# A transformer block on one core: modulation per channel, gates through memory, two heads a slot, block transposes of the output, loops written out

**Profile.** One profiled execution on the slowest core, in us unless ns is written; L12 is line 12 of the kernel. 1 busy time (PEld: TensorE's weight loads), 2 busy tenths in 40 slices (PEclk: granted clock), 3 DMA queues, 4 the chain that ended last, 5 costly groups with the idle time before them and its releaser, 6 DMA issues.

```text
span 213.6 us, 4153 instructions
## 1 busy us (share of the span) xinstructions
PE 165.1 (77%) x1496; PEld 93.5 (44%) x1496; DVE 136.2 (64%) x317; ACT 107.6 (50%) x157; POOL 81.4 (38%) x104
## 2 busy tenths in 40 slices
PE   0730171659997987997987999978955999999983
PEld 0100131314444444433544445433423688888773
DVE  1279489448288496369588497496659496846302
ACT  2000022076995884577695887977980421423230
POOL 8005905727146064029046040170192747070000
PEclk9999999999999997589999999999995799999998
DMA  5966994000000000000000000000000000101101
GB/s 99 293 170 176 386 389 134 0 0 0 5 0 3 0 3 0 0 0 0 0 0 0 2 3 0 3 2 3 0 0 0 3 0 3 57 0 58 55 0 55
DMA packets 4559, 10.15 MB, mean 48 GB/s; under 512 B 826, under 2 KB 3090, under 8 KB 4432
## 3 DMA queue, kind: packets, MB, share of 16 engines
q1 hardware_dynamic: 4206, 9.89, 14.8%
q10 hardware_dynamic: 336, 0.05, 0.1%
HBM read 8.72 MB, written 1.22 MB: 46 GB/s over the span
## 4 chain that ended last, share of the span: by engine, by line
PE 46%; DVE 21%; issue 12%; ACT 9%; DMA 6%; POOL 4%; DVEq 1%; ACTq 0%; SPq 0%
PE ps_o L1196 9%; PE ps_s L1183 7%; PE ps_o L1073 7%; PE ps_x L1100 4%; PE ps_x L999 4%; ACT pTs L541 4%; PE ps_s L1058 3%; PE ps_x L992 3%; PE ps_s L976 3%; DMA pTs<-in_w_mod 3%; DVE qst L739 2%; DVE xT L700 2%; PE ps_x L1171 2%; POOL z2s L458 2%; DMA mbc<-mod_rows 2%
## 5 line engine op out<-in xcount | busy, mean ns | idle before, releaser
L541 ACT ACTIVATE pTs<-ps_s,escale 128x1024 f32<-128x1024 f32 x64 | 69.6, 1114 | 26.9 <-PE ps_s L1058 26.6
L1073 PE MATMUL ps_o<-pTs,v 128*32 128x256 f32 x512 | 42.8, 417 | 5.4 <-ACT pTs L541 4.8
L596 ACT ACTIVATE late<-ps_s 120x512 f32<-120x512 f32 (+1 forms) x20 | 11.9, 596 | 27.2 <-PE ps_s L1183 27.2
L383 POOL COPY v<-raw 128x288 f32<-128x288 f32 x8 | 4.3, 542 | 54.8 <-PE ps_o L1073 40.3
L1058 PE MATMUL ps_s<-qT,kT 32*128 32x256 f16 x256 | 23.8, 287 | 0.4 <-ACT pTs L541 0.4
L1196 PE MATMUL ps_o<-w_sb,late 120*128 120x144 f32 (+1 forms) x160 | 20.8, 287 | 0.7 <-ACT late L596 0.7
L1196 PEld LDWEIGHTS ps_o<-w_sb,late 120*128 120x128 f32 (+1 forms) x160 | 19.9, 190 | 1.2 <-ACT late L596 1.2
L1073 PEld LDWEIGHTS ps_o<-pTs,v 128*32 128x32 f32 x512 | 11.2, 112 | 20.4 <-issue 9.5
L1183 PE MATMUL ps_s<-late,w1s 110*120 110x512 f16 (+1 forms) x80 | 19.5, 397 | 0.0
L992 PE MATMUL ps_x<-wq,xT 110*128 110x432 f16 x64 | 17.3, 427 | 1.6 <-issue 0.8
L548 ACT ACTIVATE oT<-ps_o 128x256 f32<-128x256 f32 x32 | 12.3, 385 | 12.2 <-PE ps_o L1073 12.1
(11 more groups left out here) (110 smaller groups left out, 282.5 us busy)
## 6 DMA issues: line engine op xcount, KB each, us to landing
mbc<-mod_rows SPq DMA_DIRECT2D x8, 576.0 KB, 8.5
xall<-in_x SPq DMA_DIRECT2D x1, 1152.0 KB, 8.8
late<-in_w SPq DMA_DIRECT2D x1, 990.0 KB
out<-late SPq DMA_DIRECT2D x3, 288.0 KB, 2.2
z2s<-in_w_qkv SPq DMA_DIRECT2D x1, 742.5 KB
pTs<-in_w_mod SPq DMA_DIRECT2D x1, 486.0 KB
w_sb<-in_w SPq DMA_DIRECT2D x1, 337.5 KB
out<-late SPq DMA_DIRECT2D x2, 144.0 KB, 1.8
```

The source lines that it names most:

```text
L541: nc.scalar.activation(pT[u % NP].rearrange("p g n -> p (g n)"), ps_s[:, 2 * (u % 2):2 * (u % 2) + 2, :].rearrange("p a n -> p (a n)"), AC ...
L596: nc.scalar.activation(hT[k % 2][0:FW[f], f, :], ps_s[0:FW[f], (NF * k + f) % 4, :], ACT.Gelu_apprx_tanh, scale=UNSCALE).then_inc(gelued, 1)
L1073: mm = nc.tensor.matmul(ps_o[SLOT * g:SLOT * (g + 1), j % 2, 0:N], v[par][:, i, h, :], pT[u % NP][:, g, :], start=(i == 0), stop=(i == I - 1))
```

**Starting point.**

| quantity | value |
| --- | --- |
| profiled execution, its own time | 215.8 us |
| its span | 213.6 us |
| PE (TensorE) busy | 165.1 us, 77% |
| DVE (VectorE) busy | 136.2 us, 64% |
| ACT (ScalarE) busy | 107.6 us, 50% |
| POOL (GpSimd) busy | 81.4 us, 38% |
| the 64 exponentials | 69.6 us, 1114 ns each |
| moved by DMA | 10.15 MB |
| mean granted TensorE clock | 0.957 of full speed |

**Task.**

```python
mod = swish(c) @ w_mod + b_mod
sh_msa, sc_msa, g_msa, sh_mlp, sc_mlp, g_mlp = split(mod, 6, axis=1)
xn = _ln(x) * (1 + sc_msa[:, None, :]) + sh_msa[:, None, :]
q, k, v = heads(xn @ w_qkv + b_qkv)
q = _ln(q, g_q); k = _ln(k, g_k)
attn = softmax(einsum('bhqd,bhkd->bhqk', q, k) * HD ** (-0.5))
o = einsum('bhqk,bhkd->bhqd', attn, v) @ w_proj + b_proj
x = x + g_msa[:, None, :] * o
xn2 = _ln(x) * (1 + sc_mlp[:, None, :]) + sh_mlp[:, None, :]
x = x + g_mlp[:, None, :] * (gelu(xn2 @ w1 + b1) @ w2 + b2)
```

**Patch.** Mean and deviation are applied to x as before, but the result z stays float32; TensorE transposes it, and the scale of each channel is then a scalar per partition (`a1`, `a2`), applied as the high part is read out of PSUM by ScalarE and the low part by VectorE. The shifts become rows added to the bias of the qkv and hidden products, so the 144 channels are split into 128 and 16, the latter in three copies with the bias rows. Only three gates for each batch (36 KB before, 13.5 KB now) go through memory; the gate of the attention is multiplied into `w_proj` by GpSimd. Values of two heads share a slot of 32 rows, and the output is read by VectorE with block transposes, before and after it is divided by the denominators. The loops of the batches are written out, loads are cut into pieces, and the MLP's input is prepared without stacking. The functions with the core of it, first the new ones:

```diff
+            def transpose_z(b, S):          # TensorE
+                pe.wait_ge(S.pool.sem, S.pool.after(b, "zc"))
+                if is_later(b, S):
+                    pe.wait_ge(S.lo.sem, S.lo.after(b - 1, "l3"))
+                    if b >= 3:
+                        pe.wait_ge(post.sem, post.after(b - 3, "oT"))
+                for i in range(I):
+                    nc.tensor.transpose(z_bank(b)[:, i * P:(i + 1) * P], z[:, i, 0:P], id32[:])
+                    tr = nc.tensor.transpose(z_bank(b)[0:R3, N + i * P:N + (i + 1) * P], z[:, i, P:], id32[:])
+                tr.then_inc(S.zpe.sem, 1)
+            def shift_rows(b):              # TensorE, the first batch
+                for i in range(I):
+                    nc.tensor.matmul(ps_x[:, i, 0:QKV], sh1[:, b:b + 1].broadcast_to([P, P]), wq_f[:, 0, :], start=True, stop=False)
+                    nc.tensor.matmul(ps_x[:, i, 0:QKV], sh13[:, b:b + 1].broadcast_to([BROW + 1, P]), wq_f[0:BROW + 1, 1, :],
+                                     start=False, stop=False)
+            def z_high(b, S):               # ScalarE
...
+                nc.scalar.activation(zhi[:], z_bank(b)[:, 0:N], ACT.Copy, scale=a1[:, ds(b, 1)]).then_inc(S.hi.sem, 1)
+                nc.scalar.activation(z3[0:R3, :], z_bank(b)[0:R3, N:2 * N], ACT.Copy, scale=a13[:, ds(b, 1)]).then_inc(S.hi.sem, 1)
+            def z_low(b, S):                # VectorE
...
+                nc.vector.scalar_tensor_tensor(zlo[:], z_bank(b)[:, 0:N], a1[:, ds(b, 1)], zhi[:], ALU.mult, ALU.subtract
+                                               ).then_inc(S.lo.sem, 1)
...
+            def gated_weights(n):           # GpSimd
...
+                nc.gpsimd.tensor_tensor(wpg[n % 2][:], wp[:], gates[:, n:n + 1, 0:H].broadcast_to([P, 2, H]), ALU.mult
+                                        ).then_inc(gated, 1)
+            def heads_out(n):               # VectorE
...
+                nc.vector.transpose(oS[:], ps_o[:, n % 2, :]).then_inc(post.sem, 1)
+            def channels(n):
...
+                nc.vector.transpose(oc[:], oN[:].rearrange("p t s -> p (t s)")).then_inc(post.sem, 1)
+            def residual(n):
+                dve.wait_ge(proj_pe, n + 1)
+                nc.vector.tensor_tensor(xall[:, n, :], xall[:, n, :], ps_o[:, n % 2, 0:I * H], ALU.add).then_inc(post.sem, 1)
...
             def iteration(n):               # VectorE; every call is under the conditions on n
+                    heads_out(n - 1)
                     sums(n + 1, prep)
-                    stack(n + 2, prep)
+                    normalise(n - 1)
                     norm_qk(n + 1, prep)
-                    normalise(n - 1)
                     split_k(n + 1, prep)
+                    channels(n - 1)
+                    z_low(n + 2, prep)
                     split_q(n + 1, prep)
-                    xT_out(n + 2, prep)
-                    channels(n - 1)
-                    k_out(n + 1, prep, 1 - par)
+                    k_out(n + 1, prep, (n + 1) % 2)
+                    residual(n - 1)
-                    q_out(n + 1, prep, 1 - par)
+                    q_out(n + 1, prep, (n + 1) % 2)
-                    projected(n - 1)
-                    residual(n - 1)
             def iteration(n):               # TensorE, the second half of a batch
                 values(n, 3)
+                if n:
+                    if n + 2 < B:
+                        pe.wait_ge(prep.lo.sem, prep.lo.after(n + 2, "l3"))
+                    project(n - 1)
                 scores(n, 5)
                     transpose_k(n + 1, prep)
                 values(n, 4)
-                    transpose_q(n + 1, prep)
                 scores(n, 6)
-                    project(n - 1)
+                    transpose_q(n + 1, prep)
                 values(n, 5)
                 scores(n, 7)
                 scores(n + 1, 0)
-                    pe.wait_ge(gated, n)
                     pe.wait_ge(prep.dve.sem, prep.dve.after(n + 1, "qT"))
                     make_qkv(n + 2, prep)
                 values(n, 6)
...
+            values(B - 1, 7)
+            pe.wait_ge(w1_rows, 16 * (2 * B + 1))
+            pe.wait_ge(exped, B * U)
+            hidden(0)
+            project(B - 1)
+            transpose_z2(1)
```

More of the change, by code:

```diff
@@ L35 @@
 EPS = 1e-6
-JG = 4
 SLOT = 32
+HALF = 16
 NC = 4
@@ L43 @@
 NF = 5
-FW = [FT, FT, FT, FT, MLP - 4 * FT]
+CB = H - P
+R3 = 3 * CB
+ZW = P + R3
+BROW = 64
+KQ = BROW + 2
+BROW2 = 96
+KM = BROW2 + 2
 U = 8
+NP = 3
 XS, WS = 2.0 ** 4, 2.0 ** 8
+UNIT = XS * WS
+ONE = 2.0 ** 8
 QS = 2.0 ** 12
-UNSCALE = 1.0 / (XS * WS)
 SAFE_BOUND = 60.0
 HALF_STEP = -0.5
-MODS = 8
-A1, A2, B1, B2, GA, GM, GAB, GMB = range(MODS)
+SH_A, SC_A, G_A, SH_M, SC_M, G_M = range(6)
+NB = B // 2
+T = 2 * I
+EARLY = (NB - 1) * T
+FL = NF - 1
+LW = MLP - FL * P
 class Steps:
@@ L123, in build @@
         flag = sb("flag", [P, 1], I32)
[L124 to L129, removed]
+        wq_f = sb("wq_f", [P, 2, QKV])
+        wq_m = sb("wq_m", [P, 2, 2 * NH])
+        wq_hi = sb("wq_hi", [P, QKV], F16)
+        wq_lo = sb("wq_lo", [P, QKV], F16)
+        wq_t = sb("wq_t", [R3, QKV], F16)
+        wq_3 = sb("wq_3", [KQ, B, QKV], F16)
+        bq = sb("bq", [B, 2, QKV], F16)
+        w1_f = sb("w1_f", [P, 2, MLP])
+        w1_hi = sb("w1_hi", [P, MLP], F16)
+        w1_lo = sb("w1_lo", [P, MLP], F16)
+        w1_t = sb("w1_t", [R3, MLP], F16)
+        w1_3 = sb("w1_3", [KM, NB, MLP], F16)
+        bm_f = sb("bm_f", [B, MLP])
+        bm = sb("bm", [B, 2, MLP], F16)
+        w2_sb = sb("w2_sb", [P, NF, H])
+        wp = sb("wp", [P, 2, H])
+        wpg = [sb(f"wpg{i}", [P, 2, H]) for i in range(2)]
         xall = sb("xall", [P, B, I * H])
@@ L161, in build @@
         sres = sb("sres", [P, I * NH])
[L162 to L178, removed]
+        oS = sb("oS", [P, 2 * N])
+        rden = sb("rden", [P, 2 * I * NH // 2])
+        oN = sb("oN", [P, I * NH, HALF])
+        oc = sb("oc", [P, 2 * N])
+        bst2 = sb("bst2", [P, B * I, 6])
         mv2 = sb("mv2", [P, B * I, 2])
@@ L184, in build @@
         rstd2 = sb("rstd2", [P, B * I])
[L185 to L205, removed]
+        z2 = [sb(f"z2_{i}", [P, T, ZW]) for i in range(NB)]
+        zhi2 = [sb(f"zhi2_{i}", [P, T * P], F16) for i in range(2)]
+        zlo2 = [sb(f"zlo2_{i}", [P, T * P], F16) for i in range(2)]
+        z32 = [sb(f"z32_{i}", [KM, T * P], F16) for i in range(2)]
+        hT = [sb(f"hT{i}", [P, NF, T * P]) for i in range(2)]
+        yg = sb("yg", [P, 2, I * H])
+        yo = [sb(f"yo{i}", [P, 2, I * H]) for i in range(2)]
         ps_s = ctx.enter_context(nc.psum_tensor("ps_s", [P, 4, 512], F32))
@@ L235, in build @@
+        rest_stats = Stats(sem, "rest_stats", range(3 * I, B * I))
+        gen_stats = Stats(sem, "gen_stats", range(I, B * I))
+        pre = Prep(sem, "pre", "own z0 z1 zc")
         gen_pe = sem("gen_pe")
@@ new lines, in rows_of @@
+            def rows_of(tile, w, load):
+                for c in range(NC - 1):
+                    sp.dma_start(tile[c * CW:(c + 1) * CW, 0, :], w[0:CW, c, :]).then_inc(load, 16)
+                top = P - (NC - 1) * CW
+                sp.dma_start(tile[(NC - 1) * CW:P, 0, :], w[0:top, NC - 1, :]).then_inc(load, 16)
+                for s in range(3):
+                    sp.dma_start(tile[s * CB:(s + 1) * CB, 1, :], w[top:CW, NC - 1, :]).then_inc(load, 16)
+                sp.dma_start(tile[BROW:BROW + 1, 1, :], w[3 * CW:3 * CW + 1, 0, :]).then_inc(load, 16)
@@ L304, in _ @@
+            for b in range(B):
+                for s in range(2):
+                    sp.dma_start(wq_3[BROW + s:BROW + s + 1, b, :], bq[b:b + 1, s, :]).then_inc(wq_rows, 16)
+            sp.wait_ge(late_dve.sem, late_dve.after(0, "mGB"))
             sp.dma_start(mod_rows, mrow[:].rearrange("b m h -> b (m h)")).then_inc(rows_out, 16)
@@ L323, in _ @@
         def _(pool):
[L325 to L333, removed]
@@ L412, in _ @@
-            bias_in(2)
-            def keep(n):
-                pool.wait_ge(post_dve.sem, post_dve.after(n, "x1"))
-                nc.gpsimd.tensor_copy(xb(n), x1[:]).then_inc(kept, 1)
-            def iteration(n, par, keeps=True, norms=True):
-                v_slots(n + 1, 1 - par)
-                gains(n + 1, prep)
-                if norms:
-                    standardise(n + 3, prep)
-                    modulate(n + 3, prep)
-                    bias_in(n + 3)
-                if keeps:
-                    keep(n - 2)
@@ L431, in _ @@
-            iteration(0, 0, keeps=False)
-            for b in range(4, B):
-                pool.wait_ge(mod_bc[b], 16)
-            iteration(1, 1, keeps=False)
-            with pool.Fori(1, 2) as it:
-                iteration(it * 2, 0)
-                iteration(it * 2 + 1, 1)
-            iteration(B - 4, 0)
-            iteration(B - 3, 1, norms=False)
-            iteration(B - 2, 0, norms=False)
-            pool.wait_ge(ld_w1, 16)
```

(247 more changed lines are left out.)

871 lines of the change are left out of this document (403 added, 468 removed).

**After the run.** The kernel now needs 4.4% more time.

The kernel became slower: median 224.73 us over ten runs (222.06 to 227.88) against 214.2 us (212.2 to 218.24), a ratio of 1.0445, 95% interval 1.0381 to 1.0509. Every ratio here leaves out the executions over 1.5% slower than the fastest of their kernel, so it is not the ratio of the medians beside it. The profiled execution has a span of 220.2 us (213.6 before) and a mean granted clock of 0.883 (0.957 before).

The account below looks back on a forecast made before the run. The prediction took three stretches to set the end: preparation to first scores, eight attention batches bound by a VectorE and TensorE ring, and an MLP on TensorE. 45 + 115 + 46 gave 206 us, range 197 to 215.

Parts of the forecast that it names:

- the three stretches: Whole kernel: preparation to the first scores 45 us, eight batches of attention 115 us, MLP to the end about 46 us.
- The preparation: Up to first scores: modulation broadcast off the path against added small DMAs and TensorE work; 43 to 47 us, say 45.
- The batches: Attention: 14.5 to 15 us a batch although ScalarE and TensorE lose work; together about 115 us, as before.
- The last batch: End of attention: the eighth batch was put at 11 us, within about 115 us for all eight.
- the way to the other side: Strongest counter-case: residual, wait for project and longer VectorE queue give 16 us a batch, preparation 47; about 215 us; slower 0.11.
- The ring: Attention cycle over VectorE and TensorE, from squares of q and k to the next squares; kept, 14.5 to 15 us estimated.
- The transposes of z fit in the last batch: Start of MLP: new transposes fit in the last batch, hidden(0) follows the last values at once; 6 to 8 us less.
- The four pairs keep their products: MLP on TensorE: the products of the four pairs stay as before, and about 46 us remain to the end.

**Why the prediction was wrong.**

It forecast 206 us, faster; the kernel took 224.7 us, 4.45% slower. The main cause is the new order of TensorE's and VectorE's queues in the attention: the output projection stands ahead of the fifth scores of a batch and waits there for VectorE's low part of a later batch, and the residual stands ahead of the copy of qT. With these two put back where the kernel before had them, and nothing else changed, the kernel took 207.5 us, 0.9685 of the kernel before, and the attention 110.7 us instead of 126.4. That this is near the 206 us forecast is luck: the three stretches took 43.3, 110.7 and 50.5 us where 45, 115 and 46 were put. Two smaller causes stand at the change to the MLP: transposes that wait in the last batch, and a last piece of 64 rows.

- **The preparation, put at 45 us to the first scores by setting gains off against new work: right in kind.** They came at 42.8 us in the profiled execution, 43.3 before. It is not steady: another execution with the same code in this stretch began its exponentials 5 us later, at 48.4 us, the products of its preparation taking up to 1.9 times as long (eight of them 1.93 us instead of 1.00).
- **The batches, 14.5 to 15 us each and about 115 us together: the period was nearly right, the sum was not.** The block transposes cost 0.70 to 0.71 us where 0.67 was estimated, and at full clock a batch takes 14.2 us from the squares of one batch to those of the next. But from the first exponential to the last it took 126.4 us. The estimate had one clock for all batches, though the trace of the kernel before had a batch of 18.48 us at a granted clock of 0.75 (1.00 is the high level, 2.4 GHz; a figure below it is a mean with stretches at 1.2 GHz). In the changed kernel TensorE stops for values, stops again for 1.1 us in front of the projection, and then in three of five batches the records show the low level: granted clock 0.89, 0.89 and 0.71, and 15.7, 15.7 and 17.65 us. Those excesses over 14.2 are 6.5 us. The last batch, put at 11 us, took 18.9, for the reason in the fourth point. With the projection alone moved back the period at full clock stayed at 14.17 us, four of five batches were at full clock, and the kernel took 1.0013 of the kernel before. TensorE now waited 4.8 us in all, at most 0.8 at a time, in front of the next batch's scores, against 5.2 us, at most 1.1, in front of the projection. So the sum of the waits does not decide alone; whether their place or their length does is not shown. The Trainium skill, page "TensorE: Matmul & The Clock Gate", Part 1, says that "the default state is throttled, and activity releases the throttle". The traces agree in part: after the stop of 1.1 us the projection took 2.29 us, at the low level, in one batch, but after the same stop 1.25 us, at the high one, in the next.
- **The residual in front of the copy of qT was named in the prediction as the way to the other side, at 16 us a batch.** The ring at full clock did not reach 16. The residual's place does lengthen it, but not by itself: with it alone moved back a batch at full clock still took 14.15 us. Either order holds the ring at 14.2; with both undone it is 13.0.
- **The transposes of z fit in the last batch, and the first hidden product follows the last values at once, 6 to 8 us less: wrong in the first half.** The hidden product did follow at once, but the gap was moved into the batch and not removed. The transposes of the MLP's z stand behind the third scores of the last batch in TensorE's queue, and wait 5.3 us for GpSimd, which needs the statistics of six batches first and then 3.65 us for four tiles, 866 ns a tile where VectorE had needed 347. The eight exponentials of that batch took 18.9 us where 11 were put. With those transposes behind the batch's last scores it was 13.0 us, and the kernel went from 1.0445 to 1.0205 of the kernel before. GpSimd's price could have been had from the trace of the kernel before: there it normalised two such tiles with a subtraction of 932 ns and a multiplication of 823, so 0.88 us a tile. And that the transposes stand in an ordered queue ahead of scores could be seen in the code.
- **"The four pairs keep their products": wrong.** The hidden units are now cut into four pieces of 128 and one of 64 rows, and the 40 pieces of a pair's output take 6.27 us, against 4.97 with pieces of 120 and 96. With 128 rows in the last piece too, which adds hidden units of the other batch of the pair, they took 4.90 us, and the kernel 1.0172 of the kernel before. From the first hidden product to the end, put at 46 us, it took 49.7, against 48.1 before. The Trainium skill, page "TensorEngine Tiling (Array Packing)", Key Properties, has it that "Mode switching requires drain". No run here parts such a switch from the 64-row product itself.

With the later transposes and the full last piece together the kernel took 0.9977 of the kernel before (0.983 to 1.0124), so these two would account for the loss as well. The parts add to more than the loss because the change has a real gain, seen once the order is undone: 13.0 us a batch against 14.76 in the loop of before. In five batches the new order only hides this gain: they take 77.6 us, 76.5 before and 66.5 with the order undone. What the attention loses against the kernel before, 11.7 us, stands mostly in its last two batches, 9.8 us: the order undone alone shortened them by 4.5 us, the later transposes alone by 5.3. What stays open is why the low clock came to just those batches. In five profiled executions with the projection ahead of the fifth scores 18 of 25 batches were partly at the low level, in two with it moved back 2 of 10; the runs show that moving the projection changes it, not the rule.

**What to carry to other kernels.**

When work moves in an in-order queue, write down for each wait what stands behind it: a product that nobody needs soon, placed ahead of scores that everybody needs, can hold the whole ring for as long as its slowest input. A period that agrees with the estimate at full clock is not the time of the stage; look at the granted clock of every period, before and after. And when a contraction is cut anew, time the pieces by their shape, since a short last piece can cost more than the rows it saves.

**What the hardware showed that was not expected.**

- One tile of 128x144 with a subtraction and a multiplication by two scalars of each partition took GpSimd 866 to 957 ns in the changed kernel and VectorE 347 ns in the kernel before; a product of two tensors of twice the size, 128x288, took GpSimd 933 ns.
- A piece of 64 rows after four of 128 cost 1.37 us a pair over a piece of 128 rows, 0.34 us for each of the four output tiles ((6.27 - 4.90) / 4).
- With waits of 5.2 us in all in front of the projection three of five batches were partly at TensorE's low level; with 4.8 us in all in front of the next batch's scores, one was. The same stop of 1.1 us was followed by the low level in one batch and not in the next.
- In one execution eight products of the preparation took 1.93 us instead of 1.00 while the profile's clock column had 1.00 in both; its mean granted clock, 0.930, stands above the 0.883 of a faster execution.
